# Two-layer graph convolution: the first closing chunk of four rows in split form instead of float32

**Trace summary.** One profiled execution on the slowest core, in us unless ns is written; L12 is line 12 of the kernel. 1 busy time (PEld: TensorE's weight loads), 2 busy tenths in 40 slices (PEclk: granted clock), 3 DMA queues, 4 the chain that ended last, 5 costly groups with the idle time before them and its releaser, 6 DMA issues.

```text
span 1440.3 us, 16805 instructions
## 1 busy us (share of the span) xinstructions
PE 1432.0 (99%) x6392; PEld 1180.1 (82%) x6392; DVE 1080.0 (75%) x1047; ACT 911.4 (63%) x947; POOL 0.2 (0%) x4
## 2 busy tenths in 40 slices
PE   9999999999999999999999999999999999999998
PEld 7888888888888888888888888888888888888776
DVE  7999999977877766767667667667667567677887
ACT  6888888766666655656556555556545455555676
POOL 0000000000000000000000000000000000000000
PEclk9999999999999999999999999999999999999999
DMA  9999999989899888888888878888787788988894
GB/s 384 408 408 408 405 406 401 329 328 330 317 330 333 316 270 292 295 282 289 266 279 281 280 266 277 270 258 281 267 261 267 247 257 296 327 296 324 298 321 179
DMA packets 125793, 443.90 MB, mean 308 GB/s; under 512 B 13968, under 2 KB 14736, under 8 KB 125712
## 3 DMA queue, kind: packets, MB, share of 16 engines
q1 hardware_dynamic: 125424, 442.42, 87.1%
q10 hardware_dynamic: 288, 0.39, 0.1%
HBM read 438.57 MB, written 4.19 MB: 307 GB/s over the span
## 4 chain that ended last, share of the span: by engine, by line
PE 98%; DMA 1%; DVE 0%; ACT 0%; issue 0%; SPq 0%
PE one L649 14%; PE one L640 14%; PE one L642 14%; PE again L649 11%; PE again L640 11%; PE again L642 11%; PE two L642 6%; PE two L640 6%; PE two L649 6%; PE again L626 1%; DMA a_raw<-a_t 1%; PE small L658 1%; PE one L673 1%; ACT a_hi L370 0%; DVE side L515 0%; DVE stats L525 0%
## 5 line engine op out<-in xcount | busy, mean ns | idle before, releaser
L468 DVE TENSOR_TENSOR a_lo<-a_raw,a_hi 128x1024 fp32r<-128x1024 f32 x800 | 972.7, 1224 | 336.9 <-ACT a_hi L370 293.9
L370 ACT CAST a_hi<-a_raw 128x1024 fp32r<-128x1024 f32 x800 | 844.8, 1057 | 511.8 <-PE two L649 331.0
L640 PE MATMUL one<-a_hi,x_lo 128*128 128x512 f32 x886 | 346.1, 391 | 0.4 <-ACT a_hi L370 0.4
L642 PE MATMUL one<-a_hi,x_hi 128*128 128x512 f32 x886 | 344.8, 389 | 0.0
L649 PE MATMUL one<-a_lo,x_hi 128*128 128x512 f32 x886 | 305.8, 390 | 0.1
L640 PE MATMUL again<-a_hi,h_lo 128*128 128x512 f32 x586 | 233.5, 398 | 0.0
L642 PE MATMUL again<-a_hi,h_hi 128*128 128x512 f32 x586 | 228.3, 390 | 0.0
L649 PEld LDWEIGHTS one<-a_lo,x_hi 128*128 128x128 f32 x886 | 166.0, 188 | 36.1 <-DVE a_lo L468 1.7
L640 PEld LDWEIGHTS one<-a_hi,x_lo 128*128 128x128 f32 x886 | 166.4, 188 | 35.5 <-DVE x_lo L478 1.2
L642 PEld LDWEIGHTS one<-a_hi,x_hi 128*128 128x128 f32 x886 | 166.3, 188 | 34.0
L649 PE MATMUL again<-a_lo,h_hi 128*128 128x512 f32 x586 | 180.5, 389 | 0.0
(11 more groups left out here) (72 smaller groups left out, 464.2 us busy)
## 6 DMA issues: line engine op xcount, KB each, us to landing
a_raw<-a_t SPq DMA_DIRECT2D x811, 512.0 KB, 5.2
x_again<-x_n SPq DMA_DIRECT2D x16, 256.0 KB, 5.0
side<-x_n SPq DMA_DIRECT2D x15, 256.0 KB, 6.8
out<-x_again SPq DMA_DIRECT2D x15, 256.0 KB, 4.8
h_lo_place<-a_t SPq DMA_DIRECT2D x6, 512.0 KB, 7.3
x_hi_place<-a_t SPq DMA_DIRECT2D x3, 512.0 KB, 6.6
side<-x_n ACTq DMA_DIRECT2D x1, 256.0 KB, 4.3
w_sb<-w SPq DMA_DIRECT2D x2, 64.0 KB, 4.7
```

Source lines behind the costliest of these rows:

```text
L370: nc.scalar.copy(hi(n), raw(n)).then_inc(a_hi_made, 1)
L468: nc.vector.tensor_tensor(lo(n), raw(n), hi(n), ALU.subtract).then_inc(a_lo_made, 1)
L640: nc.tensor.matmul(total(s), lo_of[:, c.kb, k], hi(n)[:, t, :], start=begins, stop=False)
L642: nc.tensor.matmul(total(s), hi_of[:, c.kb, k], hi(n)[:, t, :], start=False, stop=False)
```

**Old kernel.**

- Median of 3 runs: 1442.28 us (lowest 1441.92)
- The profiled execution: 1442.13 us, span 1440.3 us
- TensorE busy: 1432.0 us (99%)
- VectorE busy: 1080.0 us (75%)
- ScalarE busy: 911.4 us (63%)
- Chain that ended last: TensorE 98%, DMA 1%
- Closing stage, TensorE: from about 1329 us to 1434.7 us

**Task.**

```python
# x: (8192, 128), adj: (8192, 8192) float32, W1, W2: (128, 128)
h = relu(adj @ (x @ W1) + b1)
h = relu(adj @ (h @ W2) + b2)
return layernorm(x + h)          # over the last axis, eps 1e-5
```

**Change tried.** In rows 2, 3, 4 and 14 the closing stage's first chunk is no longer native but split like the other three: it gets a cast, a subtraction and six matmuls, and takes a place in the ring of `a_hi`. In these rows VectorE does `complete(w - 2)` in front of the subtraction of the first chunk; otherwise it does so in front of that of the second.

```diff
+ALL_SPLIT = (2, 3, 4, 14)
+
...
             self.chunks.append(Chunk(CLOSE, r, blocks - GROUP + i // CHUNKS, i % CHUNKS, [("close", r)], home,
-                                     i == 0 and home is None))
+                                     i == 0 and home is None and r not in ALL_SPLIT))
...
-                if i == 1 and w >= 2:
+                if i == (0 if w in ALL_SPLIT else 1) and w >= 2:
                     complete(w - 2)
```

**Estimate beforehand.** The prediction took TensorE to bound the closing stage. 1442.3 us less 1.4 us gain plus 3.0 us of waits gave 1443.9 us; it then predicted 1443.7 us, range 1441.4 to 1445.2.

**After the run.** Run time stayed within half a per cent, up by 0.16%.

Over 22 executions each, the changed kernel took 1444.5 us (median; 1444.1 to 1445.3) and the kernel before 1442.14 us (1441.8 to 1442.8, but for the one of 3761.64 us): 2.4 us longer, a ratio of 1.0016 with a 95% interval of 1.0010 to 1.0022. The profiled execution took 1444.61 us with a span of 1442.8 us, 2.5 us more than before.

A forecast was written before the change was run, and what follows sets the result against it.

The forecast's parts named there:

- the sum it was drawn from: Whole kernel: 1442.3 us before, less 1.4 us gain, plus 3.0 us of waits, gives 1443.9 us.
- The gain of a split chunk: TensorE, closing stage: a split chunk takes 1.59 us instead of 1.95 us, 0.36 us shorter; four give 1.4 us.
- The wait: TensorE before the product with W2: waits 0.5 us for the finished row's sum in each changed row; 3.0 us altogether.
- ScalarE's order as a part of the wait: Copy of b2, square root (rows 4, 14) and normalisation (row 14) delay the fourth cast further, by 0.1 to 0.7 us.
- VectorE "full, but not over": Changed rows: VectorE has 1.14 us more, about 6.5 us without the inversion, in a row of 6.4 to 6.9 us.

**Why the prediction was nearly right, and where it fell short.**

The prediction was 1443.7 us with a range of 1441.4 to 1445.2; the time was 1444.5 us, inside the range, 2.4 us longer than before where about 1.5 us had been forecast. The forecast lies 0.2 us under the sum it was drawn from, 1443.9 us, without a reason given; the sum itself fell 0.6 us short.

**The main cause.** Splitting the first chunk of a row (a cast on ScalarE, a subtraction on VectorE and six matmuls in place of two float32 matmuls) gives it one of the four places of the rounded part `a_hi`. The cast of that row's fourth chunk then has to wait until TensorE has used the last chunk of the row before. Behind that cast stand the subtraction, and behind the subtraction the finished row's sum, which TensorE needs after only two chunks for the product with W2. TensorE waited 0.34, 0.45, 0.64 and 0.91 us for it in rows 2, 3, 4 and 14, where it had not waited at all. With the rounded part of those four chunks laid in free columns elsewhere, and all the work still done, the kernel took 1441.64 us: 2.9 us less than the changed kernel and 0.5 us less than the kernel before. That run shows the cause; whether it is truly faster than the kernel before stays open, as the interval of that ratio includes 1.

**The gain of a split chunk, forecast at 0.36 us.** It holds. With the rounded part in a place of its own, row 14 took 6.34 us from product to product instead of 6.73 us before, 0.39 us less.

**The wait, forecast at 0.5 us in each row and 3.0 us in all with what ScalarE's order adds.** The size holds closely, in row 2 partly by luck, as told below. The four rows took 5.48, 7.07, 7.26 and 7.42 us where before they took 5.37, 6.75, 6.76 and 6.73 us. With the gain of 0.36 us taken off the latter, the waits cost 0.47, 0.68, 0.86 and 1.05 us, 3.06 us together. That is more than the 2.34 us which the trace calls idle, because the matmuls overlap when nothing stops them: without a wait the product began 0.46 us after the last group of two matmuls (1417.49 - 1417.03), with one 0.95 us after it in row 2 (1343.46 - 1342.51). And the product that had waited ran 1.16 us instead of 1.05 us: the load of its weights, which in the kernel before began 0.23 us ahead of the first matmul (1342.85 and 1343.08), began together with it. With the row behind it this brings some 0.2 us more (row 5 6.45 us instead of 6.37, row 15 6.47 instead of 6.37).

**ScalarE's order as a part of the wait, estimated at 0.1 to 0.7 us.** It holds in rows 3, 4 and 14. With the fourth cast put ahead of the copy of b2 and the square root, the waits became 0.34, 0.34, 0.34 and 0.38 us and the kernel took 1443.61 us, 0.9 us less; row 2 alone had nothing from ScalarE's order. Row 14 had the longest wait: a normalisation of four tiles, 1.69 us, also stands between its casts, and the third began behind it at 1420.29, the fourth at 1421.95. The Trainium skill, "PSUM — Partial Sum Buffer", section "Engine vs sequencer instructions", says that the queues of ScalarE and VectorE are strictly first in, first out; the trace agrees, as the fourth cast and the sum each began only when the work written ahead of them was done, although the sum's own input had been ready since TensorE ended the row.

**VectorE "full, but not over".** This step missed for rows 2 to 4. With the rounded parts in a place of their own VectorE worked without a gap from one finished sum to the next, 6.47 us, where TensorE could have done a row in 6.39 us. In row 2 TensorE still waited 0.25 us, and in rows 3 and 4 the loads of the product's weights waited 0.26 and 0.25 us for the sum; some 0.6 us of the gain were lost there. In the changed kernel the same shortage makes most of row 2's wait: that row took 5.48 us, and still 5.40 us without the ring place. Of the 3.06 us of the four waits 2.56 us go with the ring place (0.08, 0.60, 0.80 and 1.08 us in rows 2, 3, 4 and 14), and 0.50 us stay. So the forecast of 0.5 us for row 2 was met through a cost that the prediction had put at nothing, which is luck. In row 14, which stands behind row 13 with three subtractions, nothing was lost to VectorE.

**The step that was short: the sum left out what lies outside the four rows.** Within them and the rows right behind, the profile gives 3.06 + 0.08 + 0.10 - 4 x 0.36 = 1.80 us more, near to the forecast 3.0 - 1.4 = 1.6 us. The span grew by 2.5 us. The other 0.7 us are in four small pieces: 0.27 us before the closing stage, 0.04 us in rows 6 to 13, 0.12 us in row 15, and 0.27 us at the very end.
- The piece of row 15 comes from the change: ScalarE did two rows' normalisations, eight tiles in 3.25 us from 1430.97, and the square root of row 14 had to stand behind them until 1434.12; TensorE waited 0.63 us for the last sum where before it waited 0.52 us. When row 14 alone was split, the same stretch took 4.39 us instead of 4.30, so it goes with that row.
- The piece at the start is there before the changed code runs. It was 0.31 us with the fourth cast put ahead, 0.09 us with the rounded parts in a place of their own, and nothing with row 14 alone. Part of it is the first wait for a cast, 0.52 us instead of 0.36 us. Each of these is one profiled execution, and executions of the changed kernel differ by up to 1.2 us among themselves. The cause of this piece stays open.
- The piece at the end is one pause of 0.29 us on VectorE between two tiny operations of the last inverse root. It was in every variant in which rows 2, 3, 4 and 14 were split, and neither in the kernel before nor with row 14 alone. Its cause was not tried and stays open.

**The other half of the change.** With the finished sum left behind the first chunk's subtraction, as it was before the change, the kernel took 1448.01 us, and two of the waits (rows 2 and 3) were 1.70 us each. Taking the sum first is right and worth 3.5 us, once these rows are split; it cannot undo the wait, since the subtraction of the fourth chunk still stands ahead of the sum.

**No backlog into row 14.** With row 14 alone split, the kernel took 1442.96 us, 0.8 us more than the kernel before (a ratio whose interval includes 1), with the same wait of 0.91 us. Whether rows 2, 3 and 4 hand VectorE's lateness to each other was not tried.

**What to carry to other kernels.**

Before giving a chunk to a cheaper path, count the buffer places that it takes. Here one more user of a ring of four moved the fourth cast of a row from "after the last row's third chunk" to "after its last", and that cost 0.6 to 1.1 us in three rows (0.08 us in the fourth, where VectorE was late anyway) to gain 0.36 us in each. And count the work on the other engines row by row: with the ring place given back VectorE, busy 75% over the whole kernel, was the next limit in three rows. Follow what stands behind the delayed instruction in the same engine's order: the harm came through the sum behind the subtraction, while every matmul of the chunks themselves had its inputs in time. A bottleneck at 99% busy loses by a wait of a third of a microsecond that no share of busy time shows; the idle time in front of one instruction does.

**What the runs showed of the hardware.**

- A split chunk of six float32r matmuls of 512 columns is 0.36 us shorter in TensorE's sequence than two float32 matmuls of 512 columns (1.59 us against 1.95 us up to the second matmul of the next chunk, at the full granted clock), and a whole row confirmed 0.39 us.
- A group of eight short matmuls (128 columns) took 1.16 us instead of 1.05 us when the load of its weights had to wait for VectorE. In the kernel before that load began 0.22 to 0.23 us ahead of the group's first matmul; in the four rows of the changed kernel it began with it, at most 0.01 us ahead. With the rounded parts in a place of their own two groups (rows 3 and 4) took 1.16 and 1.15 us though no wait shows in front of their matmuls; it shows in front of their weight loads, 0.26 and 0.25 us.
